# A decoder layer with a selective scan: convolution of the second token half on GpSimd, first chain and first scan by channel halves

**Profiler page.** One profiled execution on the slowest core, in us unless ns is written; L12 is line 12 of the kernel. 1 busy time (PEld: TensorE's weight loads), 2 busy tenths in 40 slices (PEclk: granted clock), 3 DMA queues, 4 the chain that ended last, 5 costly groups with the idle time before them and its releaser, 6 DMA issues.

```text
span 198.5 us, 2042 instructions
## 1 busy us (share of the span) xinstructions
PE 159.1 (80%) x600; PEld 83.6 (42%) x600; DVE 177.5 (89%) x208; ACT 149.4 (75%) x228; POOL 135.7 (68%) x130
## 2 busy tenths in 40 slices
PE   7876899999999659969695696489999855979480
PEld 7222345443356324435462141186544432544460
DVE  1598989989999999989999999969999889799983
ACT  6598998469999514999999298663987389788660
POOL 7000069756799689998999999994787255088833
PEclk9999999999999979999999699969999995799979
DMA  5999263221111311211111232121100000001012
GB/s 145 340 434 423 104 200 107 56 104 54 55 59 53 99 60 48 63 53 53 53 53 64 64 83 58 54 88 68 54 0 2 0 0 0 3 0 53 26 53 79
DMA packets 7977, 16.70 MB, mean 84 GB/s; under 512 B 1016, under 2 KB 2304, under 8 KB 7456
## 3 DMA queue, kind: packets, MB, share of 16 engines
q1 hardware_dynamic: 7968, 16.59, 24.7%
HBM read 15.47 MB, written 1.11 MB: 84 GB/s over the span
## 4 chain that ended last, share of the span: by engine, by line
PE 27%; DVE 25%; POOL 24%; issue 12%; ACT 11%; POOLq 0%; DVEq 0%; ACTq 0%
POOL cs L931 12%; PE p_y L321 10%; DVE state L1125 7%; DVE cs L1268 3%; POOL wraw L938 3%; PE p_g L341 3%; ACT decay L645 3%; DVE p_b L1117 3%; DVE hmax L1273 2%; POOL prod L908 2%; DVE delta L1093 2%; POOL prod L914 2%; PE p_b L240 2%; PE p_g L376 2%; PE p_y L251 1%
## 5 line engine op out<-in xcount | busy, mean ns | idle before, releaser
L931 POOL TENSOR_TENSOR cs<-state,c_ring 128x1024 f32<-128x1024 f32 (+1 forms) x32 | 74.7, 2338 | 35.7 <-DMA c_ring<-bc_dram 21.8
L1125 DVE TENSOR_TENSOR_SCAN state<-decay,p_b 128x1024 f32<-128x1024 f32 x32 | 72.8, 2279 | 1.0 <-ACT decay L645 0.9
L321 PE MATMUL p_y<-cs,ident 128*128 128x512 f32 x128 | 62.8, 617 | 1.6 <-DVE y L1176 1.6
L645 ACT ACTIVATE decay<-delta,a_neg 128x510 f32<-128x510 f32 x64 | 42.3, 709 | 4.9 <-DVE state L1125 4.8
L1117 DVE TENSOR_TENSOR p_b<-du,p_g 128x1024 f32<-128x1024 f32 x32 | 39.1, 1223 | 4.7 <-PE p_g L302 3.4
L321 PEld LDWEIGHTS p_y<-cs,ident 128*128 128x128 f32 x128 | 25.1, 198 | 22.4 <-issue 18.0
L302 PE MATMUL p_g<-bc,sel 96*128 96x512 bf16 x32 | 12.6, 393 | 11.4 <-DVE p_b L1117 10.4
L828 ACT ACTIVATE state<-cs,magic,hr 128x1024 f32<-128x1024 f32 (+1 forms) x9 | 10.1, 1140 | 4.8 <-DVE hr L1287 4.8
L341 PE MATMUL p_g<-ident,prod 128*128 128x128 f32 x72 | 10.7, 310 | 3.2 <-POOL prod L914 2.3
L1037 POOL TENSOR_SCALAR wraw<-state 128x1024 bf16<-128x1024 f32 x7 | 7.3, 1043 | 8.5 <-ACT state L828 8.5
L341 PEld LDWEIGHTS p_g<-ident,prod 128*128 128x128 f32 x72 | 10.1, 220 | 6.6 <-issue 4.0
(11 more groups left out here) (178 smaller groups left out, 277.7 us busy)
## 6 DMA issues: line engine op xcount, KB each, us to landing
c_ring<-bc_dram SPq DMA_DIRECT2D x32, 256.0 KB, 3.1
xt_sb<-xt SPq DMA_DIRECT2D x2, 512.0 KB, 6.8
x_sb<-x SPq DMA_DIRECT2D x1, 1024.0 KB, 8.4
wraw<-wgate SPq DMA_DIRECT2D x1, 1024.0 KB, 10.5
wraw<-wup SPq DMA_DIRECT2D x1, 1024.0 KB, 12.4
wraw<-wdown SPq DMA_DIRECT2D x1, 1024.0 KB, 14.4
out<-decay SPq DMA_DIRECT2D x8, 128.0 KB, 1.9
wqkv_sb<-wqkv SPq DMA_DIRECT2D x1, 768.0 KB, 5.9
```

Source lines behind the costliest of these rows:

```text
L321: mm = pe.matmul(p_y[:, cols(h)], ident[:], cs[:, i % CSLOTS, cols(h)], start=(n == 0), stop=(n == DS - 1))
L645: ins = act.activation(decay[:, k, h, :, 1:S], delta[:, h, cols(c)].rearrange("p (b s) -> p b s", b=2)[:, :, 1:S], ACT.Exp, scale=a_neg[:, ...
L931: pool.tensor_tensor(cs[:, k, 0:n * BANK].rearrange("p (h t) -> p h t", h=n), state[:, b, 0:n * BANK].rearrange("p (h t) -> p h t", h=n), ...
L1125: dve.tensor_tensor_scan(state[:, i % STATES, :], decay[:, i % 2].rearrange("p h b s -> p (h b s)"), inj(i), 0.0, ALU.mult, ALU.add).then_ ...
```

**Old kernel.**

- time, median of 3 runs: 198.89 us (198.84 to 199.62)
- profiled execution, its time / its span: 200.5 us / 198.5 us
- PE busy: 159.1 us (80%)
- VectorE (DVE) busy: 177.5 us (89%)
- ScalarE (ACT) busy: 149.4 us (75%)
- GpSimd (POOL) busy: 135.7 us (68%)
- 32 scans on VectorE: 72.8 us, 2.28 each
- 32 injections on VectorE: 39.1 us, 1.22 each
- 32 products with C on GpSimd: 74.7 us, 2.34 each
- GpSimd, scaling of 128x1024 to bfloat16: 1.04 us each

**Reference program.**

```python
x = jnp.einsum('ed,bld->bel', in_proj_w, hidden_states)          # 256 channels, 4 x 256 tokens
xp = jnp.pad(x, ((0, 0), (0, 0), (DC - 1, 0)))                   # DC = 4 taps
xc = conv(xp, conv_w)                                            # depthwise, causal
u = silu(xc + conv_b)
x_dbl = jnp.einsum('ke,bel->bkl', x_proj_w, u)
dt_lo, Bm, Cm = x_dbl[:, :8], x_dbl[:, 8:24], x_dbl[:, 24:]      # 8 step rows, 16 B rows, 16 C rows
delta = softplus(einsum('er,brl->bel', dt_proj_w, dt_lo) + dt_proj_b)
state = state * exp(delta * A) + (delta * u) * B                 # along the tokens, for 16 n
y = sum over n of state * C
...
```

**Modification.** The taps of the second token half leave ScalarE and VectorE: ScalarE copies the two projections from PSUM to SBUF (`raw`), and GpSimd computes the whole convolution there, one scaling for each channel half and tap and an addition over both halves. In the first token half Silu and the projection run by channel halves. The projection's step rows and one copy of its B/C rows are adjacent, and one copy brings both to SBUF, ahead of `bc3`; before, they were two copies, the C rows' one after the first decays. The first key/value tile is copied out after the first decays. du of the first token half and the first unit's injection and scan are done by channel halves.

The names of semaphores are left out of the diff.

```diff
@@ -72,7 +72,7 @@
         inp_sb = sb("inp_sb", [DM, DI])
         par_sb = sb("par_sb", [P, HALF, NPAR])
         xproj_sb = sb("xproj_sb", [P, HALF, PARTS * BC + DR])
-        dtproj_sb = sb("dtproj_sb", [DR, DI])
+        dtproj_sb = sb("dtproj_sb", [BC + DR, DI])
         wraw = sb("wraw", [P, 3, 2048])
         wq = sb("wq", [P, 3, 2048], BF16)
 
...
@@ -122,8 +122,10 @@
         conv = delta
         tmp = prod[0:PARTS * BC, 3, :]
         mid = prod[0:PARTS * BC, 2, 0:E].bitcast(BF16)
-        c_rows = ctx_sb[BC:2 * BC, :]
-        dt_lo = ctx_sb[0:DR, :]
+        c_rows = ctx_sb[0:BC, :]
+        dt_lo = ctx_sb[BC:BC + DR, :]
+        raw = prod[:, 4:6, :]
+        taps = prod[:, 0:2, :]
         ot_sb = xt_sb
         xq = qkv[:, :, 0:E // 2].bitcast(BF16)
         xqt = qkv[:, :, E // 2:E].bitcast(BF16).rearrange("p t (e o) -> p t e o", e=2)
...
@@ -202,7 +204,7 @@
             sp.dma_start(wqkv_sb[:], wqkv).then_inc(s_wqkv, 16)
             sp.dma_start(xt_sb[:, :, cols(0)], xt[:, :, cols(0)]).then_inc(s_xt0, 16)
             sp.dma_start(xproj_sb[:], xproj).then_inc(s_proj, 16)
-            sp.dma_start(dtproj_sb[:], dtproj).then_inc(s_proj, 16)
+            sp.dma_start(dtproj_sb[BC:BC + DR], dtproj).then_inc(s_proj, 16)
             sp.dma_start(xt_sb[:, :, cols(1)], xt[:, :, cols(1)]).then_inc(s_xt1, 16)
             sp.dma_start(wo_sb[:], wo).then_inc(s_wo, 16)
             sp.dma_start(x_sb[:], x).then_inc(s_x, 16)
...
@@ -272,11 +274,12 @@
 
             def x_proj(c, dst):
                 for h in range(HALF):
+                    pe.wait_ge(s_u, h + 1 if c == 0 else 3)
                     mm = pe.matmul(dst, xproj_sb[:, h, :], u[:, h, cols(c)], start=(h == 0), stop=(h == 1))
                 mm.then_inc(s_xdbl, 1)
 
             def dt_proj(h, c, dst):
-                pe.matmul(dst, dtproj_sb[:, h * P:(h + 1) * P], dt_lo[:, cols(c)], start=True,
+                pe.matmul(dst, dtproj_sb[BC:BC + DR, h * P:(h + 1) * P], dt_lo[:, cols(c)], start=True,
                           stop=True).then_inc(s_dt, 1)
 
             def subtract(lo):
...
@@ -289,9 +292,8 @@
             key_value(0, p_t[:, cols(1)])
 
             pe.wait_ge(s_proj, 32)
-            pe.wait_ge(s_u, 1)
             x_proj(0, p_x4)
-            pe.wait_ge(s_dtlo, 1)
+            pe.wait_ge(s_crows, 1)
             pe.wait_ge(s_conv, 6)
             for h in range(HALF):
                 dt_proj(h, 0, p_y[:, cols(h)])
...
@@ -303,7 +305,7 @@
 
             pe.wait_ge(s_sel, 1)
             pe.wait_ge(s_low, 1)
-            pe.wait_ge(s_conv, 12)
+            pe.wait_ge(s_raw, 2)
             b_row(0)
             key_value(1, p_x)
 
...
@@ -404,7 +406,6 @@
                     qkv_tile(5)
                     turn_values()
                 if j == 4:
-                    pe.wait_ge(s_u, 2)
                     pe.wait_ge(s_ot_sb, 1)
                     x_proj(1, p_x[0:PARTS * BC + DR])
                 if j == 5:
...
@@ -590,15 +591,12 @@
                 act.wait_ge(s_qkp, 2 * (t - 6) + 2)
                 act.activation(qkv[:, t, BANK:3 * E], p_x[:, 0:E], ACT.Copy).then_inc(s_qkp_sb, 1)
 
-            def dt_out(c, src):
+            def rows_out(c, src):
                 act.wait_ge(s_xdbl, c + 1)
-                act.activation(dt_lo[:, cols(c)], src[PARTS * BC:PARTS * BC + DR], ACT.Copy).then_inc(s_dtlo, 1)
+                act.activation(ctx_sb[0:BC + DR, cols(c)], src[2 * BC:3 * BC + DR], ACT.Copy).then_inc(s_crows, 1)
 
             def high_out(c, src):
                 act.activation(bc3[:, cols(c)], src[0:PARTS * BC], ACT.Copy).then_inc(s_high, 1)
-
-            def rows_out(c, src):
-                act.activation(c_rows[:, cols(c)], src[0:BC], ACT.Copy).then_inc(s_crows, 1)
 
             def softplus(h, src):
                 act.wait_ge(s_dt, h + 1)
...
@@ -613,24 +611,26 @@
             act.wait_ge(s_pick, 1)
             act.activation(sel[:], pick[:].unsqueeze(2).to_broadcast([PARTS * BC, DS, P]), ACT.Copy).then_inc(s_sel, 1)
 
-            def tap(h, c):
-                act.wait_ge(s_xin, 2 * c + h + 1)
-                act.activation(conv[:, h, cols(c)], xin(h, c), ACT.Identity,
+            def tap(h):
+                act.wait_ge(s_xin, h + 1)
+                act.activation(conv[:, h, cols(0)], xin(h, 0), ACT.Identity,
                                scale=par_sb[:, h, DC - 1:DC], bias=par_sb[:, h, DC:DC + 1]).then_inc(s_tap, 1)
 
             act.wait_ge(s_par, 16)
-            tap(0, 0)
-            tap(1, 0)
+            tap(0)
+            tap(1)
             link(act.activation(a_neg[:], par_sb[:, :, DC + 3:], ACT.Exp))
             link(act.activation(a_neg[:], a_neg[:], ACT.Copy, scale=-1.0))
-            tap(0, 1)
-            tap(1, 1)
             link(act.activation(spare[:, 0:1], mhalf[:, 0:1], ACT.Silu))
-            act.wait_ge(s_conv, 6)
-            act.activation(u[:, :, cols(0)], conv[:, :, cols(0)], ACT.Silu).then_inc(s_u, 1)
+            for h in range(HALF):
+                act.wait_ge(s_conv, 3 * h + 3)
+                act.activation(u[:, h, cols(0)], conv[:, h, cols(0)], ACT.Silu).then_inc(s_u, 1)
+                if h == 0:
+                    for k in range(HALF):
+                        act.wait_ge(s_xin, 3 + k)
+                        act.activation(raw[:, k, :], xin(k, 1), ACT.Copy).then_inc(s_raw, 1)
             act.activation(spare[:, 1:2], mhalf[:, 0:1], ACT.Softplus)
-            key_value_out(0, p_t[:, cols(1)])
-            dt_out(0, p_t[:, cols(0)])
+            rows_out(0, p_t[:, cols(0)])
             high_out(0, p_t[:, cols(0)])
             for h in range(HALF):
                 softplus(h, p_y[:, cols(h)])
...
@@ -645,6 +645,8 @@
                     ins = act.activation(decay[:, k, h, :, 1:S],
                                          delta[:, h, cols(c)].rearrange("p (b s) -> p b s", b=2)[:, :, 1:S],
                                          ACT.Exp, scale=a_neg[:, h, n:n + 1])
+                    if i == 0 and h == 0:
+                        ins.then_inc(s_dec0, 1)
                 ins.then_inc(s_decay, 1)
 
             def probs(l):
...
@@ -728,15 +730,14 @@
 
             act.wait_ge(s_zero, 1)
             decays(0)
-            act.wait_ge(s_split, 1)
-            rows_out(0, p_t[:, cols(0)])
+            key_value_out(0, p_t[:, cols(1)])
             decays(1)
             key_value_out(1, p_x)
             for i in range(2, UNITS):
                 decays(i)
                 if i == 2:
                     qkv_out(2)
-                    act.wait_ge(s_conv, 12)
+                    act.wait_ge(s_conv1, DC - 1)
                     act.activation(u[:, :, cols(1)], conv[:, :, cols(1)], ACT.Silu).then_inc(s_u, 1)
                     qkv_out(3)
                 if i == 3:
...
@@ -745,9 +746,8 @@
                     qkv_out(5)
                     o_out(0)
                 if i == 5:
-                    dt_out(1, p_x)
+                    rows_out(1, p_x)
                     high_out(1, p_x)
-                    rows_out(1, p_x)
                 if i == 6:
                     act.wait_ge(s_rest, 1)
                     act.activation(bc3[BC:2 * BC, cols(1)], p_x[BC:2 * BC], ACT.Copy)
...
@@ -902,6 +902,26 @@
             pool.memset(eps[:], LN_EPS)
             pool.memset(decay[:], 0.0).then_inc(s_zero, 1)
 
+            def halves(a):
+
+                return a.rearrange("p h (b s) -> p h b s", b=2)
+
+            pool.wait_ge(s_par, 16)
+            for j in range(DC):
+                w = DC - 1 - j
+                for h in range(HALF):
+                    if j == 0:
+                        pool.wait_ge(s_raw, h + 1)
+                        ins = pool.tensor_scalar(conv[:, h, cols(1)], raw[:, h, :], par_sb[:, h, w:w + 1],
+                                                 par_sb[:, h, DC:DC + 1], ALU.mult, ALU.add)
+                    else:
+                        ins = pool.tensor_scalar(taps[:, h, :], raw[:, h, :], par_sb[:, h, w:w + 1], 1.0, ALU.mult,
+                                                 ALU.mult)
+                link(ins)
+                if j >= 1:
+                    acc = halves(conv[:, :, cols(1)])[:, :, :, j:]
+                    pool.tensor_tensor(acc, acc, halves(taps)[:, :, :, 0:S - j], ALU.add).then_inc(s_conv1, 1)
+                    pool.wait_ge(s_conv1, j)
             qs = qkv[:].rearrange("p (l h) w -> p l h w", l=L)
 
             def query_keys(l, m, n, slot):
...
@@ -1081,18 +1101,15 @@
                 ins = dve.tensor_scalar(d_diag[:, h, :], ident[:], par_sb[:, h, DC + 2:DC + 3], None, ALU.mult)
             ins.then_inc(s_ddiag, 1)
 
-            done = {}
-            for h, c, j in ([(0, 0, j) for j in range(1, DC)] + [(1, 0, j) for j in range(1, DC)] +
-                            [(h, 1, j) for j in range(1, DC) for h in range(HALF)]):
+            for h, j in [(h, j) for h in range(HALF) for j in range(1, DC)]:
                 if j == 1:
-                    dve.wait_ge(s_tap, 2 * c + h + 1)
```

(38 more changed lines are left out.)

**Effect.** Slower: a run takes 2.1% more time than it did.

The changed kernel takes 202.49 us (median of 4 runs, 202.12 to 205.13), the kernel before 199.25 us (4 runs, 198.84 to 200.92): ratio 1.0208, 95% interval 1.0143 to 1.0272. Two further comparisons of the same two kernels gave 1.0129 (1.0040 to 1.0218) and 1.0118 (1.0043 to 1.0194). The loss is real; the three ratios put it between 1.2 and 2.1%, and their intervals reach from 0.4 to 2.7%. Ratios are taken from undisturbed executions and medians from all, so the two need not agree to the last half per cent. The profiled execution took 202.3 us, with a span of 200.1 us.

The account below looks back on a forecast made before the run. One chain to the first scan, then nearly always busy VectorE, was taken to bound the kernel: 3.3 us less 0.9 gives 2.4, about 1.0 absorbed; 198.9 + 1.4 = 200.3 us, range 198.2 to 201.8.

Parts of the forecast that it names:

- The copy of the key tile and the halves of Silu and projection gain 0.9 us: Starting chain before the first scan: key/value tile copy and part of Silu and projection come off, about 0.9 us together.
- The engines take turns: VectorE beside GpSimd's convolution: cast and subtraction wait about 0.5 us each, one later step 2.3 us; 3.3 us added.
- Two half scans behind half injections cost as much as one: First unit of the scan loop on VectorE: dividing injection and scan into halves brings little.
- the case of a gain: Short VectorE steps pay one short wait; 0.9 us kept less PE's queue: 198.3 us; faster by over 0.5% had chance 0.14.
- Later waits of VectorE for broadcast rows take up about 1.0 us: VectorE's waits for broadcast rows, 1.4 us up to 46 us, absorb about 1.0 us of the first scan's 2.4 us delay.
- The six taps taken from VectorE bring nothing: Convolution at the start: these taps ran while VectorE waited for the rows, so removing them gains nothing.

**Why the prediction was wrong.**

The prediction said 200.3 us (198.2 to 201.8) and slower; measured were 202.49 us and 1 to 2% slower. The direction and the mechanism held, the size did not: two terms of the sum failed, and a part of the loss lies outside all of its terms.

**The main cause of the loss: VectorE's steps that read two tiles of SBUF, or cast or copy within it, stand still while a GpSimd instruction works there, and the change put GpSimd's convolution beside just these steps of the starting chain.** Cast, subtraction, copy and du of the first token half took 0.62 + 1.06 + 0.69 + 3.05 = 5.42 us in the changed kernel and 0.42 + 0.68 + 0.28 + 1.29 = 2.67 us with three of the four taps left out on GpSimd and everything else the same: 2.75 us. That kernel took 199.11 us where the changed one took 202.84 in the same comparison. Of these 3.7 us the start accounts for 2.4, by which the second scan and every one up to the 24th of 32 came earlier; another 1.05 us by the 31st scan go with shorter waits for TensorE at a higher granted clock (1.00 against 0.79 from 128 to 136 us), and that is not the stand-still. With the taps back on VectorE and ScalarE the kernel took 200.64 us. The convolution moved to GpSimd in the kernel before, and nothing else changed, made that kernel slower by 1.1% (1.0034 to 1.0192), with 3.5 us more in these four steps. The Trainium skill says this too: SBUF — State Buffer, section "SBUF: two separate sides", has VectorE and GpSimd share a pair of ports that is "an exclusive lock, not a bandwidth split", held for the whole instruction. By that rule, the traces agree: a half of du that began at 18.32, 0.09 us behind an addition of 1.98 us, took 2.45 us instead of 0.69, and with the additions cut into quarters the longest half took 1.12 us.

Point by point:

- *The copy of the key tile and the halves of Silu and projection gain 0.9 us.* The split of the B/C rows on VectorE started 1.33 us earlier in the trace (15.15 against 16.48). Better than said.
- *The engines take turns; cast and subtraction wait 0.5 us each, one later step 2.3 us, 3.3 us in all.* Measured 0.20, 0.38, then 0.41 for the copy, which had no term, and 1.76 for du, behind an addition of 1.98 us and not of 2.35: 2.75 us. The mechanism right, the sum 0.55 too high.
- *Two half scans behind half injections cost as much as one.* This failed. From the first injection to the second scan passed 6.96 us by halves, 6.42 before, and 6.36 with the first unit undivided in the changed kernel. The two half units themselves cost 0.12 us more (3.71 us to the next injection instead of 3.59). The rest is a queue: the second broadcast row waits for the second half injection, which now comes after the first half scan; the query tile stands behind that row in PE's queue, and the third row behind the tile, for which VectorE waited 0.91 us instead of 0.48. Cost: 0.54 to 0.6 us. The prediction named this queue only for the case of a gain, and put it at nothing in its sum.
- *Later waits of VectorE for broadcast rows take up about 1.0 us.* This is the step that failed most, a term for which the prediction gave no reason. The delay of the second scan was -1.33 + 2.75 + 0.54 = 1.96 us by these terms, 2.01 in the trace, and at the 31st scan 1.68 us were left: 0.33 us were taken up, not 1.0. The three waits that the kernel before has up to 46 us, 0.48, 0.47 and 0.45 us, became 0.91, one too short to be listed, and 0.45: only the second gave way. That the others stay because PE and ScalarE start later along with VectorE is a reading; no run tests it, and it doesn't hold everywhere, since with the convolution alone moved, in the kernel before, 1.1 of 3.2 us were taken up by the 31st scan.
- *The six taps taken from VectorE bring nothing.* With the taps back on VectorE the split started 0.66 us later (15.81 against 15.15, the half projection of the second channel half came later), and yet the second scan 2.05 us earlier.

In the two traces these misses nearly cancel: 0.43 and 0.55 us made the sum too high, 0.54 and 0.67 too low, so that the sum's 1.4 us lie near the 1.7 at the last scans (and 1.6 between the spans, 200.1 and 198.5). That nearness is luck. Added to the 198.9 us from which the prediction started, even 1.7 us give 200.6, inside the range.

What carried the time out of the range is outside these terms, and its cause is not settled. The two profiled executions took 200.5 and 202.3 us, 1.8 apart, but the first was 1.25 us above the median of its kernel. The medians differ by 3.2, 2.9 and 1.4 us in the three comparisons; runs of one kernel spread by 2 to 5 us, in one case 8.8. Three things on record belong to the open part:

- TensorE's clock at the start, for which the prediction had no term. It fell to half in all three traces of the changed kernel. In two the fall was hidden behind the stand-still; in the third, an execution of 205.2 us and so 2.9 above the median beside it, it was 0.50 from 18 to 30 us, the query tile's eight matmuls took 5.33 us instead of 2.75, VectorE waited 3.87 us for the third broadcast row instead of 0.91, and the second scan started almost 4 us later than in the other two. How often this happens, and whether it also happens in the kernel before, of which there is one trace, is not known.
- The time outside the span. It is 1.8 to 2.0 us at the median in the kernel before and 2.2 to 2.5 with the whole convolution on GpSimd, 0.4 us more, unexplained (2.0 with the additions in quarters).
- The rest of the change. With the taps on VectorE it isn't neutral: 1.0096 (1.0033 to 1.0159), with its second scan at the time of before. In its trace the granted clock from 186 us to the end was 0.58 against 0.85 before, and 0.62 in the one other trace with the taps on VectorE. Of its ten executions the five with a mean granted clock of 0.913 to 0.922 took 201.07 to 202.65 us, the five with 0.930 to 0.947 took 199.29 to 200.21; in the kernel before 3 of 25 were at 0.922 or lower. The two go together; that the clock is the cause is not shown.

Placing the row projection ahead of the key/value tile, against a late transfer, changed nothing (1.0117 against 1.0118). With it in place, taking the convolution off GpSimd brought 1.5 us between medians but nothing in the ratio (1.0138 against 1.0117), so the worth of the stand-still in time rests on the other comparisons.

**What to carry to other kernels.**

An idle GpSimd isn't free room: before work is moved there, list the VectorE steps in the same stretch that read two SBUF tiles or cast or copy in SBUF, and charge each with the rest of the GpSimd instruction in front of it; steps that read PSUM and one SBUF tile kept their length (0.69 us for the split's first step in both kernels, in the changed one beside an addition). If the move must be, keep the GpSimd instructions short there (quarters cut du's longest wait from 1.76 to 0.43 us, and the first injection came 0.4 to 0.6 us earlier). And when a unit is split into halves, look at who waits for its second half: here a whole PE queue did.

**What the runs showed of the hardware.**

- The waits go both ways: beside VectorE's steps two scalings of 128x512 on GpSimd took 1.84 and 2.20 us in the changed kernel; two that ran with VectorE idle took 1.35.
- The end of a held step follows from the end of GpSimd's instruction. A half of du, 128x512, ended 0.55 us after the addition in front of it (20.21 to 20.76), as VectorE's last product of 128x512 did in the kernel before (0.89 us, ending at 151.46, GpSimd's at 150.91); du over 1024 columns, in the kernel before with only the convolution moved to GpSimd, ended 1.08 us after (22.12 to 23.20).
- TensorE's clock fell from its full level, 2.4 GHz, to 1.2 GHz within the first 30 us in the traces of the changed kernel and of all the variants, ten in all, and not in the one of the kernel before. The stretch view, PE busy and granted clock, first of the changed kernel, then of the kernel before:

```profile
14.00:18.00 4.00, 1.98 (x4) 1.00 1.01 422
18.00:22.00 4.00, 3.61 (x5) 0.60 0.81 334
```

```profile
14.00:18.00 4.00, 3.18 (x7) 1.00 1.02 424
18.00:22.00 4.00, 2.88 (x8) 1.00 0.73 301
```

  It had been busy 1.98 of 4 us there instead of 3.18. The key/value tile that ran at the low level took 3.41 us instead of 1.88, in this trace hidden behind VectorE's stand-still; in another of the same kernel, where the clock stayed at 0.50 up to 30 us, it was not, and VectorE waited 3.87 us. The Trainium skill, TensorE: Matmul & The Clock Gate, has just these two levels in its section "What's actually happening"; the trace agrees, with 1.00 and, from 20 to 22 us, 0.50 of the full clock.
